# Pixels loaded in contraction order instead of transposed on the chip, in a fused patch-embedding, attention and ternary-MLP kernel

## The chip, the cores and the metric

The kernel runs on one core of a Trainium2 chip. Its time is the device time in microseconds (us); the median of three runs is 1924.59 us (1921.38 to 1924.67). TensorE (PE) multiplies matrices, its weight loads are a row of their own (PEld), VectorE (DVE), ScalarE (ACT) and GpSimd (POOL) do the rest, and SyncE (SP) issues the DMAs. Each engine works through its own list in order and waits on semaphores for the others.

## The reference

Inputs are 64 images of 3 x 224 x 224 float32 pixels and 64 texts of 32 rows of 256. What is computed, cut to what matters:

```python
patches = x.reshape(B, 3, 14, 16, 14, 16).transpose(0, 2, 4, 1, 3, 5).reshape(B, 196, 768)
h = patches @ W_embed + b_embed + pos_embed          # 196 tokens of 256
h = concatenate([h, txt], axis=1)                    # 228 tokens
q, k, v = heads(layernorm(h) @ Wq.T), heads(... Wk.T), heads(... Wv.T)   # 16 heads of 16
h = h + softmax(causal(q @ k.T / 4)) @ v @ Wo.T + bo
z = gelu(rms(layernorm(h)) @ ternary(w_up).T)        # 1024 wide
h = h + rms(z) @ ternary(w_down).T
```

## The kernel before

Images are worked on in pairs, 32 of them. A call of `step(t)` is called a pass here; there are 33, and then an ending written out by hand. Pass t works on four pairs at once: stage A (pair t) loads pixels, embeds them, normalizes, makes queries and keys; stage B (pair t-1) makes values, the causal scores by rows and their maxima; stage C (pair t-2) makes scores by columns, exponentials and the weighted values; stage D (pair t-3) does the output projection and the MLP. All four are live in passes 3 to 31. A pass has six rounds, k = 0 to 5, and each engine has the same skeleton: in each round `scores_rows` fills the four score banks of PSUM, VectorE takes maxima of them (`maxima_unit`, L1048 to L1064), `scores_columns` fills the same banks again, ScalarE takes their exponential (`exponential`, L742), and the next round follows. Between these two, "dense" work is laid into each round by hand.

All dense work shares three PSUM banks. The list `DENSE` names each piece in the order in which TensorE reaches it in a pass, and the place in it, modulo 3, is the bank. `emptied` (L210) looks back in the list for the last piece that used the same bank and returns the semaphore that says that this bank has been read; TensorE waits for it before it writes the piece. `released` names these semaphores: `v["mq"]` for the transposed maxima ("mt") once VectorE has folded them into the queries (`maxima_in_queries`, L1066, L1071), `v["h"]` for the transposed hidden rows ("ht") once `hidden` (L1076, L1084) has added the positions, `v["h2"]` for the projection ("o"), `a["km"]` and `a["q"]` for keys and queries ("qk"), `v["pix"]` for pixels.

The maxima of a pair are transposed in two halves by TensorE (`maxima_rows`, L573, L580): the second half at the end of round 5, folded in by VectorE in round 0 of the next pass, behind that round's maxima. The buffer `mx` has one copy, so that `maxima_unit` of round 3 waits until the first half has been transposed (`pe["mt"]`).

Pixels come from DRAM as rows of the image (84 partitions, two halves), are reordered by ScalarE (`reorder`, L697, L705), transposed on TensorE in 28 pieces of 84 x 84 elements into six dense bank uses (`pixels`, L363, L370), rounded to the high part by ScalarE (`pixels_hi`, L718) and subtracted for the low part by VectorE (`pixels_lo`, L1005), all per bank. `embed` (L374) multiplies high and low parts with the embedding weights.

## Time and profile before

| | |
|---|---|
| Median of 3 runs | 1924.59 us |
| Span of the profiled execution, first to last instruction | 1923.1 us |
| PE busy | 1847.9 us (96%) |
| PE weight loads busy | 1553.9 us (81%) |
| DVE busy | 1573.7 us (82%) |
| ACT busy | 1310.0 us (68%) |
| POOL busy | 732.6 us (38%) |
| DMA, share of 16 engines | 16.6% |
| Mean granted TensorE clock | 0.986 |

The profiled execution's span is 1.5 us under the median of the runs, which is taken as what lies around it. A matmul's duration holds its pipeline, so that back-to-back matmuls overlap: what one costs the stream is the distance from its start to the start of the next, not its duration. The same holds, to a tenth of a us, for VectorE and ScalarE. PEclk is the clock granted to TensorE, 1.00 for 2.4 GHz and 0.50 for 1.2 GHz.

### The profile page before, as it was taken

Reading aid. Unit: us, or ns where it says so; the run is one execution under the profiler, and the core shown is the slowest. Engines: PE = TensorE matmul, PEld = TensorE weight load, DVE = VectorE, ACT = ScalarE, POOL = GpSimd, SP = SyncE. Lnnn points to the kernel's source line nnn. Section 1 sums busy time; section 2 is a strip of 40 time slices with the busy share of each in tenths; the row PEclk is TensorE's granted clock in tenths of the full one; section 3 lists DMA queues with packets and bytes.
Section 4 is the critical chain, followed back from the end, with each engine's and each line's share of the span. In section 5 each row is a group of like instructions: output and inputs, shape, how many; then the busy total and the mean of one; then the engine's idle time right before and its main releaser. Section 6 shows DMA issues by size and latency. Waiting matters only on the chain.

```text
span 1923.1 us, 57163 instructions
## 1 busy us (share of the span) xinstructions
PE 1847.9 (96%) x24066; PEld 1553.9 (81%) x24066; DVE 1573.7 (82%) x2687; ACT 1310.0 (68%) x1920; POOL 732.6 (38%) x649
## 2 busy tenths in 40 slices
PE   5779999999999999999999999999999999999886
PEld 4668888888888888888888888888888888888765
DVE  4678888888888888888888888888888888888866
ACT  3447776676776677777677777667677767777643
POOL 1123433444333444333444343344433344434333
PEclk8899999999999999999999999999999999999988
DMA  5111112111112111112211111211111211111010
GB/s 143 30 45 33 54 54 57 53 39 45 44 53 58 53 52 40 35 52 58 56 54 39 34 54 53 57 53 43 43 41 53 58 52 55 40 33 41 29 36 25
DMA packets 66102, 93.54 MB, mean 49 GB/s; under 512 B 10082, under 2 KB 59718, under 8 KB 65592
## 3 DMA queue, kind: packets, MB, share of 16 engines
q1 hardware_dynamic: 65848, 89.90, 16.6%
q8 instruction: 191, 3.13, 0.7%
q14 instruction: 63, 0.52, 0.1%
HBM read 45.03 MB, written 14.94 MB: 31 GB/s over the span
## 4 chain that ended last, share of the span: by engine, by line
PE 89%; issue 3%; ACT 3%; DVE 3%; DMA 1%; POOL 1%; SPq 0%; POOLq 0%; ACTq 0%; DVEq 0%
PE dense L352 49%; PE score L352 23%; PE pvps L352 8%; PE dense L370 3%; PE dense L409 3%; PE dense L398 2%; PE dense L580 2%; ACT vp L784 1%; ACT pr L742 1%; DMA sq<-x 1%; DVE mx L1057 1%; POOL acc L1341 0%; ACT xn L791 0%; DVE pT_lo L1005 0%; DVE mx L1062 0%
## 5 line engine op out<-in xcount | busy, mean ns | idle before, releaser
L1329 POOL TENSOR_SCALAR_AFFINE_SELECT pr<-pr 114x1368 f32<-114x1368 f32 x190 | 253.0, 1332 | 514.6 <-ACT pr L742 514.5
L742 ACT ACTIVATE pr<-score 114x1824 f32<-114x1824 f32 x190 | 321.0, 1690 | 59.4 <-PE score L352 59.0
L1029 DVE TENSOR_TENSOR gl<-g 128x456 f16<-128x456 f32 x256 | 227.1, 935 | 19.8 <-ACT g L751 19.3
L1341 POOL TENSOR_TENSOR acc<-acc,sq 128x456 f32<-128x456 f32 x190 | 233.6, 1229 | 22.8
L1057 DVE TENSOR_REDUCE mx<-score 114x4 f32<-114x912 f32 x192 | 211.5, 1101 | 25.4 <-PE score L352 25.3
L352 PE MATMUL dense<-wdn,g 128*114 128x256 bf16 x992 | 228.5, 278 | 1.5 <-ACT g L751 1.1
L352 PE MATMUL dense<-wdn,gl 128*114 128x256 bf16 x992 | 223.2, 273 | 0.0
L352 PE MATMUL score<-qm,km 32*114 32x228 f32 (+1 forms) x4096 | 203.8, 324 | 15.9 <-DVE mx L1059 7.9
L352 PE MATMUL score<-km,qm 32*114 32x228 f32 (+1 forms) x4096 | 202.7, 323 | 7.0 <-ACT pr L742 7.0
L352 PEld LDWEIGHTS score<-qm,km 32*114 32x114 f32 x4096 | 156.9, 174 | 60.0 <-issue 50.7
L1015 DVE RECIPROCAL rs<-rs 128x228 f32<-128x228 f32 x128 | 200.4, 1565 | 4.4 <-DMA cxraw<-cxraw 4.4
L352 PEld LDWEIGHTS score<-km,qm 32*114 32x114 f32 x4096 | 155.9, 174 | 38.7 <-issue 16.0
L352 PE MATMUL pvps<-pr,vp 114*32 114x228 f32 x4048 | 174.7, 313 | 2.2 <-POOL pr L1329 1.7
L751 ACT ACTIVATE g<-dense 128x456 f32<-128x456 f32 x256 | 141.6, 553 | 26.0 <-PE dense L352 23.6
L352 PEld LDWEIGHTS pvps<-pr,vp 114*32 114x32 f32 x4048 | 110.2, 109 | 52.6 <-issue 6.3
L718 ACT ACTIVATE pT_hi<-dense 128x420 fp32r<-128x420 f32 (+1 forms) x192 | 90.9, 538 | 83.7 <-PE dense L370 83.4
L811 ACT ACTIVATE cxraw<-pvps 128x456 f32<-128x456 f32 x128 | 70.0, 547 | 111.3 <-PE pvps L352 111.2
L1005 DVE TENSOR_TENSOR pT_lo<-dense,pT_hi 128x420 fp32r<-128x420 f32 (+1 forms) x192 | 99.4, 559 | 55.5 <-ACT pT_hi L718 55.5
L352 PE MATMUL dense<-pT_hi,we_hi 128*128 128x392 f32 x384 | 141.4, 368 | 3.3 <-DVE pT_lo L1005 2.4
L1347 POOL TENSOR_TENSOR pw<-ve,exps 114x8 f32<-114x8 f32 x32 | 53.0, 1656 | 239.5 <-DVE ve L1245 239.5
L759 ACT ACTIVATE sq<-g 128x456 f32<-128x456 f32 x256 | 142.0, 582 | 3.2 <-POOL acc L1341 3.2
L352 PE MATMUL dense<-xT_hi,wup 128*128 128x456 f16 x512 | 141.5, 358 | 1.0 <-DVE xT_lo L1009 1.0
(145 smaller groups left out, 4540.6 us busy)
## 6 DMA issues: line engine op xcount, KB each, us to landing
pix<-x SPq DMA_DIRECT2D x32, 588.0 KB
sq<-x SPq DMA_DIRECT2D x32, 588.0 KB
rs<-cxraw SPq DMA_DIRECT2D x256, 57.0 KB, 2.0
cxraw<-cxraw SPq DMA_DIRECT2D x256, 57.0 KB, 2.0
out<-h SPq DMA_DIRECT2D x64, 228.0 KB
h<-txt SPq DMA_DIRECT2D x32, 64.0 KB, 4.7
km<-wqkvo SPq DMA_DIRECT2D x1, 1024.0 KB, 14.4
h<-w_upT SPq DMA_DIRECT2D x1, 1024.0 KB, 14.9
```

What stands on the lines that cost most here:

```text
L352: return nc.tensor.matmul(*args, **kw)
L718: act(dst, src, ACT.Copy).then_inc(a["pix"], 1)
L742: act(probs(pair, q), score[0:R, :, 0:4 * R], ACT.Exp, scale=float(HD) ** -0.5).then_inc(a["exp"], 1)
L751: act(g[:, m], bank_of("up", m)[:, 0:T2], ACT.Gelu).then_inc(a["gelu"], 1)
L759: act(sq[:, m % 4], g[:, m], ACT.Square).then_inc(a["sq"], 1)
L811: act(raw[:, k % 2].rearrange("p y s -> p (y s)"), pvps[:, 0:T2], ACT.Copy).then_inc(a["raw"], 1)
L1005: tt(lo, src, hi, ALU.subtract).then_inc(v["pix"], 1)
L1015: nc.vector.reciprocal(rs[:, k % 2], rs[:, k % 2]).then_inc(v["rs"], 1)
L1029: tt(gl[:, m], g[:, m], hi_view(g[:, m]), ALU.subtract).then_inc(v["gl"], 1)
L1057: nc.vector.tensor_reduce(mx[:, m, 1, x:128:32], score[0:R, :, 0:2 * R], AX.X, ALU.max)
L1329: nc.gpsimd.affine_select(out=blocks, in_=blocks, compare_op=ALU.is_ge, fill=0.0, base=0, pattern=[[0, 4], [0, n], [1, R]], channel_multip ...
L1341: tt(acc[:], sq[:, 0] if m == 1 else acc[:], sq[:, m % 4], ALU.add).then_inc(p["acc"], 1)
```

## The change

`kernel()` now lays the pixels out on the host so that DRAM holds, for each pair and half, 128 partitions (the contraction index) by 1176 values, and one DMA per half loads a tile `xin` as such. `reorder` and `pixels` are gone with their semaphores. ScalarE rounds and VectorE subtracts one half at a time, 128 x 1176 elements from SBUF to SBUF instead of six PSUM pieces of 420 or 336. The load of the next pair's half waits for `pixels_lo` of this one, and stands on SyncE behind `repack` of round 0 or 1. `DENSE` loses six "pix" entries and a spare moves to its end, so that nearly every piece gets another bank and another predecessor. Three pieces of dense work change rounds: the second `values` from round 3 to the end of round 0 (its copy on ScalarE from round 3 to round 1), the first `maxima_rows` from the end of round 2 to round 3 behind `hidden_rows`, and the first `maxima_in_queries` from round 2 to round 3, ahead of `hidden`.

```diff
-DENSE = [("o", 0), ("o", 1), ("v", 0), ("pix", 0), ("pix", 1), ("pix", 2), ("pix", 3), ("pix", 4),
-         ("emb", 0), ("pix", 5), ("x2t", 0), ("spare", 0), ("x2t", 1), ("up", 0), ("up", 1), ("up", 2), ("up", 3),
+DENSE = [("o", 0), ("o", 1), ("v", 0), ("v", 1), ("emb", 0), ("x2t", 0), ("x2t", 1), ("up", 0), ("up", 1),
...
+         ("mt", 0), ("dn", 0), ("ss", 0), ("dn", 1), ("xt", 0), ("xt", 1), ("qk", 0), ("qk", 1), ("qk", 2),
+         ("qk", 3), ("mt", 1), ("spare", 0)]
...
             def load_pixels(pair, ph):
-                half = slice(ph * PCOLS // 2, (ph + 1) * PCOLS // 2)
-                sp.dma_start(pixel_halves[ph], xp[bass.ds(pair * P**Rows 1.** Busy time by stretch: all passes with every stage; us, engines, PEclk, DMA.

```profile
143.28:1796.76 1653.48, 1651.65 (x21809) 1391.69 (x21808) 1402.61 (x2407) 1184.07 (x1741) 664.64 (x581) 1.00 0.17 48
```

**Rows 2.** Timeline, TensorE, start of a pass: start, busy us, engine, line, tiles.

```profile
941.51 0.55 PE L580 MATMUL dense<-ident,mx 114*128 114x114 f32 x4
...
941.99 1.05 PE L352 MATMUL score<-km,qm 32*114 32x228 f32 x24
...
943.31 0.37 PE L352 MATMUL dense<-wa_hi,ct_hi 128*114 128x256 f32 x1
...
944.11 0.28 PE L352 MATMUL dense<-wa_hi,ct_hi 128*114 128x256 f32 x1
```

**Rows 3.** Timeline, VectorE, the same start of a pass.

```profile
943.43 1.11 DVE L1057 TENSOR_REDUCE mx<-score 114x4 f32<-114x912 f32 x1 [0.44 <-PE score L352]
...
945.47 1.28 DVE L1071 SCALAR_TENSOR_TENSOR qm<-dense,spare,qm 128x456 f32<-128x456 f32 x2
...
946.67 1.28 DVE L1038 TENSOR_TENSOR h<-dense,h 114x512 f32<-114x512 f32 x2
```

**Rows 4.** Timeline, TensorE, pixel transposes in rounds 0 and 1.

```profile
950.12 1.47 PE L370 MATMUL dense<-ident,g 84*128 84x84 f32 x14
...
951.52 1.04 PE L352 MATMUL score<-km,qm 32*114 32x228 f32 x16
...
952.73 0.94 PE L370 MATMUL dense<-ident,g 84*128 84x84 f32 x10
...
953.47 0.42 PE L352 MATMUL dense<-pT_hi,we_hi 128*128 128x392 f32 x1
```

**Rows 5.** Timeline, VectorE, round 1, between the two maxima.

```profile
954.47 0.15 DVE L1105 TENSOR_TENSOR rm<-pw 114x4 f32<-114x4 f32 x1
...
955.35 1.10 DVE L1059 TENSOR_REDUCE mx<-score 114x4 f32<-114x912 f32 x1
```

**Rows 6.** Timeline, TensorE, round 3.

```profile
974.07 1.09 PE L398 MATMUL dense<-ident,hT 128*114 128x128 f32 x8
...
974.91 0.36 PE L352 MATMUL dense<-wa_hi,aT_hi 128*114 128x256 f32 x1
...
976.51 1.37 PE L352 MATMUL pvps<-pr,vp 114*32 114x228 f32 x32
...
977.81 1.05 PE L352 MATMUL score<-qm,km 32*114 32x228 f32 x24
...
978.79 0.32 PE L352 MATMUL dense<-wdn,g 128*114 128x256 bf16 x1
```

**Rows 7.** Timeline, VectorE, round 3.

```profile
974.76 1.10 DVE L1057 TENSOR_REDUCE mx<-score 114x4 f32<-114x912 f32 x1
...
975.78 1.10 DVE L1062 TENSOR_REDUCE mx<-score 114x8 f32<-114x912 f32 x1
...
976.79 1.27 DVE L1084 TENSOR_TENSOR h<-dense,posb 114x512 f32<-114x512 f32 x2
```

**Rows 8.** Groups by line, VectorE, both inputs in SBUF: busy, mean ns, idle before.

```profile
L962 DVE TENSOR_TENSOR we_lo<-km,we_hi 128x1536 fp32r<-128x1536 f32 x1 | 1.7, 1747 | 0.0
...
L970 DVE TENSOR_TENSOR wa_lo<-km,wa_hi 128x2048 fp32r<-128x2048 f32 x1 | 2.3, 2293 | 5.1 <-ACT wa_hi L831 5.1
```

**Rows 9.** Timeline, TensorE, two of four waits of 2.2 to 2.9 us.

```profile
106.07 0.51 PE L370 MATMUL dense<-ident,g 84*128 84x84 f32 x4 [2.85 <-DVE pT_lo L1005]
...
1848.52 1.01 PE L352 MATMUL score<-qm,km 32*114 32x228 f32 x8 [2.23 <-DVE mx L1062]
```

**Rows 10.** Busy time by stretch, behind two such waits: PEclk 0.50.

```profile
107.90:111.30 3.40, 3.40 (x29) 3.14 (x30) 0.79 (x2) 2.09 (x2) 0.00 (x0) 0.50 0.25 74
...
1824.90:1831.60 6.70, 6.01 (x60) 5.24 (x64) 5.30 (x7) 3.11 (x6) 5.46 (x5) 0.50 0.00 0
```

**Rows 11.** Chain of waits at the start: start us, us, what.

```profile
1.73 10.33 DMA sq<-x
...
17.57 3.31 PE dense L352 x9
```
, P**Rows 1.** Busy time by stretch: all passes with every stage; us, engines, PEclk, DMA.

```profile
143.28:1796.76 1653.48, 1651.65 (x21809) 1391.69 (x21808) 1402.61 (x2407) 1184.07 (x1741) 664.64 (x581) 1.00 0.17 48
```

**Rows 2.** Timeline, TensorE, start of a pass: start, busy us, engine, line, tiles.

```profile
941.51 0.55 PE L580 MATMUL dense<-ident,mx 114*128 114x114 f32 x4
...
941.99 1.05 PE L352 MATMUL score<-km,qm 32*114 32x228 f32 x24
...
943.31 0.37 PE L352 MATMUL dense<-wa_hi,ct_hi 128*114 128x256 f32 x1
...
944.11 0.28 PE L352 MATMUL dense<-wa_hi,ct_hi 128*114 128x256 f32 x1
```

**Rows 3.** Timeline, VectorE, the same start of a pass.

```profile
943.43 1.11 DVE L1057 TENSOR_REDUCE mx<-score 114x4 f32<-114x912 f32 x1 [0.44 <-PE score L352]
...
945.47 1.28 DVE L1071 SCALAR_TENSOR_TENSOR qm<-dense,spare,qm 128x456 f32<-128x456 f32 x2
...
946.67 1.28 DVE L1038 TENSOR_TENSOR h<-dense,h 114x512 f32<-114x512 f32 x2
```

**Rows 4.** Timeline, TensorE, pixel transposes in rounds 0 and 1.

```profile
950.12 1.47 PE L370 MATMUL dense<-ident,g 84*128 84x84 f32 x14
...
951.52 1.04 PE L352 MATMUL score<-km,qm 32*114 32x228 f32 x16
...
952.73 0.94 PE L370 MATMUL dense<-ident,g 84*128 84x84 f32 x10
...
953.47 0.42 PE L352 MATMUL dense<-pT_hi,we_hi 128*128 128x392 f32 x1
```

**Rows 5.** Timeline, VectorE, round 1, between the two maxima.

```profile
954.47 0.15 DVE L1105 TENSOR_TENSOR rm<-pw 114x4 f32<-114x4 f32 x1
...
955.35 1.10 DVE L1059 TENSOR_REDUCE mx<-score 114x4 f32<-114x912 f32 x1
```

**Rows 6.** Timeline, TensorE, round 3.

```profile
974.07 1.09 PE L398 MATMUL dense<-ident,hT 128*114 128x128 f32 x8
...
974.91 0.36 PE L352 MATMUL dense<-wa_hi,aT_hi 128*114 128x256 f32 x1
...
976.51 1.37 PE L352 MATMUL pvps<-pr,vp 114*32 114x228 f32 x32
...
977.81 1.05 PE L352 MATMUL score<-qm,km 32*114 32x228 f32 x24
...
978.79 0.32 PE L352 MATMUL dense<-wdn,g 128*114 128x256 bf16 x1
```

**Rows 7.** Timeline, VectorE, round 3.

```profile
974.76 1.10 DVE L1057 TENSOR_REDUCE mx<-score 114x4 f32<-114x912 f32 x1
...
975.78 1.10 DVE L1062 TENSOR_REDUCE mx<-score 114x8 f32<-114x912 f32 x1
...
976.79 1.27 DVE L1084 TENSOR_TENSOR h<-dense,posb 114x512 f32<-114x512 f32 x2
```

**Rows 8.** Groups by line, VectorE, both inputs in SBUF: busy, mean ns, idle before.

```profile
L962 DVE TENSOR_TENSOR we_lo<-km,we_hi 128x1536 fp32r<-128x1536 f32 x1 | 1.7, 1747 | 0.0
...
L970 DVE TENSOR_TENSOR wa_lo<-km,wa_hi 128x2048 fp32r<-128x2048 f32 x1 | 2.3, 2293 | 5.1 <-ACT wa_hi L831 5.1
```

**Rows 9.** Timeline, TensorE, two of four waits of 2.2 to 2.9 us.

```profile
106.07 0.51 PE L370 MATMUL dense<-ident,g 84*128 84x84 f32 x4 [2.85 <-DVE pT_lo L1005]
...
1848.52 1.01 PE L352 MATMUL score<-qm,km 32*114 32x228 f32 x8 [2.23 <-DVE mx L1062]
```

**Rows 10.** Busy time by stretch, behind two such waits: PEclk 0.50.

```profile
107.90:111.30 3.40, 3.40 (x29) 3.14 (x30) 0.79 (x2) 2.09 (x2) 0.00 (x0) 0.50 0.25 74
...
1824.90:1831.60 6.70, 6.01 (x60) 5.24 (x64) 5.30 (x7) 3.11 (x6) 5.46 (x5) 0.50 0.00 0
```

**Rows 11.** Chain of waits at the start: start us, us, what.

```profile
1.73 10.33 DMA sq<-x
...
17.57 3.31 PE dense L352 x9
```
), half]).then_inc(s_pix[ph], 16)
+                if began(pair - 1):
+                    sp.wait_ge(v["pix"], count(2, pair - 1, ph + 1))
+                    apart(sp)
+                sp.dma_start(xin[:, ph], x[pair, :, ph]).then_inc(s_pix[ph], 16)
...
                     if A and k == 1:
-                        pixels(t, 3)
-                        pixels(t, 4)
                         embed(t, 0, 0)
-                        pixels(t, 5)
...
                     if Bm and k == 3:
-                        values(t - 1, 1)
+                        maxima_rows(t - 1, 0)
...
                     if Bm and k == 0:
                         values(t - 1, 0)
-                    if A and k == 0:
-                        pixels(t, 0)
-                        pixels(t, 1)
-                        pixels(t, 2)
+                        values(t - 1, 1)
...
-                    if Bm and k == 2:
-                        maxima_rows(t - 1, 0)
...
+            def pixels_hi(pair, ph):
                 eng.wait_ge(s_pix[ph], count(16, pair, 16))
+                if ph == 0 and began(pair - 1):
+                    eng.wait_ge(pe["emb"], count(2, pair - 1, 2))
+                act(pT[0][:, ph], xin[:, ph], ACT.Copy).then_inc(a["pix"], 1)
...
+            def pixels_lo(pair, ph):
+                eng.wait_ge(a["pix"], count(2, pair, ph + 1))
+                tt(pT[1][:, ph], xin[:, ph], pT[0][:, ph].bitcast(F32), ALU.subtract).then_inc(v["pix"], 1)
...
-                    if Bm and k == 2:
-                        maxima_in_queries(t - 1, 1 - u, 0)
                     if Cc and k == 2:
                         collect(t - 2, 1)
+                    if Bm and k == 3:
+                        maxima_in_queries(t - 1, 1 - u, 0)
```

TensorE at the start of a pass, from the last rows of the first scores to the projection's first two groups (`wa_hi,ct_hi` and its like, six matmuls a group). Before:

```order
L352 MATMUL score<-cmask,idm 114x3x18 x4
L352 MATMUL dense<-wa_hi,ct_hi 114x256 [waits a_q,v_ct]
L352 MATMUL dense<-wa_hi,ct_lo 114x256
L352 MATMUL dense<-wa_lo,ct_hi 114x256
L352 MATMUL dense<-wa_hi,ct_hi 114x256
L352 MATMUL dense<-wa_hi,ct_lo 114x256
L352 MATMUL dense<-wa_lo,ct_hi 114x256
L352 MATMUL dense<-wa_hi,ct_hi 114x256 [waits a_km]
L352 MATMUL dense<-wa_hi,ct_lo 114x256
```

And in the changed kernel:

```order
L320 MATMUL score<-cmask,idm 114x3x18 x4
L320 MATMUL dense<-wa_hi,ct_hi 114x256 [waits a_km,v_ct]
L320 MATMUL dense<-wa_hi,ct_lo 114x256
L320 MATMUL dense<-wa_lo,ct_hi 114x256
L320 MATMUL dense<-wa_hi,ct_hi 114x256
L320 MATMUL dense<-wa_hi,ct_lo 114x256
L320 MATMUL dense<-wa_lo,ct_hi 114x256
L320 MATMUL dense<-wa_hi,ct_hi 114x256 [waits v_mq]
L320 MATMUL dense<-wa_hi,ct_lo 114x256
```

The six matmuls are the same; the second group, whose bank was last read by the copy of keys (`a_km`), now waits for `v_mq`, the folding of the second half of the maxima into the queries, since "mt" 1 is now the piece before "o" 1 in its bank.

TensorE in round 3, behind the scores by rows. Before, `hT` are the hidden rows, and the values follow them:

```order
L352 MATMUL score<-cmask,idm 114x3x18 x4
L398 MATMUL dense<-ident,hT 114x128 [waits a_emb,a_gelu]
L398 MATMUL dense<-ident,hT 114x128 x3
L398 MATMUL dense<-ident,hT 82x128 [waits v_mq]
L398 MATMUL dense<-ident,hT 82x128 x3
L352 MATMUL dense<-wa_hi,aT_hi 114x256 [waits a_emb]
L352 MATMUL dense<-wa_hi,aT_lo 114x256
```

And in the changed kernel, where the transposes of the maxima (`mx`) stand there and the weighted values (`pvps`) follow:

```order
L320 MATMUL score<-cmask,idm 114x3x18 x4
L355 MATMUL dense<-ident,hT 114x128 [waits a_emb,a_gelu]
L355 MATMUL dense<-ident,hT 114x128 x3
L355 MATMUL dense<-ident,hT 82x128 [waits a_gelu]
L355 MATMUL dense<-ident,hT 82x128 x3
L537 MATMUL dense<-ident,mx 128x114 [waits a_emb,v_max]
L537 MATMUL dense<-ident,mx 128x114 x3
L320 MATMUL pvps<-pr,vp 32x228 [waits a_raw,p_mask]
L320 MATMUL pvps<-pr,vp 32x228 x3
```

The four transposes of the maxima moved behind the scores of round 3, the values moved away to round 0.

VectorE at the same place, from the last low part of the MLP (`gl`) to the addition of the positions (`h`). Before:

```order
L1029 TENSOR_TENSOR gl<-g 128x456 [waits a_gelu] x7
L1071 SCALAR_TENSOR_TENSOR qm<-dense,spare,qm 128x2x228 [waits pe_mt]
L1071 SCALAR_TENSOR_TENSOR qm<-dense,spare,qm 128x2x228
L1015 RECIPROCAL rs<-rs 128x228 [waits s_cx1]
L1018 TENSOR_TENSOR cxraw<-cxraw,rs 128x228 [waits v_rs]
L1057 TENSOR_REDUCE mx<-score 114x4 [waits pe_mt,pe_s]
L1062 TENSOR_REDUCE mx<-score 114x8
L1084 TENSOR_TENSOR h<-dense,posb 114x512 [waits s_out,pe_ht]
```

And in the changed kernel:

```order
L949 TENSOR_TENSOR gl<-g 128x456 [waits a_gelu] x7
L935 RECIPROCAL rs<-rs 128x228 [waits s_cx1]
L938 TENSOR_TENSOR cxraw<-cxraw,rs 128x228 [waits v_rs]
L977 TENSOR_REDUCE mx<-score 114x4 [waits pe_mt,pe_s]
L982 TENSOR_REDUCE mx<-score 114x8
L991 SCALAR_TENSOR_TENSOR qm<-dense,spare,qm 128x2x228 [waits pe_mt]
L991 SCALAR_TENSOR_TENSOR qm<-dense,spare,qm 128x2x228
L1004 TENSOR_TENSOR h<-dense,posb 114x512 [waits s_out,pe_ht]
```

The two operations that fold the maxima into the queries (`qm`) went from ahead of the two maxima (`mx`) to behind them and ahead of `h`; the first maximum waits for `pe_mt` in both, but that signal now comes from round 3.

## Rows read from the trace of the kernel before

**Rows 1.** Busy time by stretch: all passes with every stage; us, engines, PEclk, DMA.

```profile
143.28:1796.76 1653.48, 1651.65 (x21809) 1391.69 (x21808) 1402.61 (x2407) 1184.07 (x1741) 664.64 (x581) 1.00 0.17 48
```

**Rows 2.** Timeline, TensorE, start of a pass: start, busy us, engine, line, tiles.

```profile
941.51 0.55 PE L580 MATMUL dense<-ident,mx 114*128 114x114 f32 x4
...
941.99 1.05 PE L352 MATMUL score<-km,qm 32*114 32x228 f32 x24
...
943.31 0.37 PE L352 MATMUL dense<-wa_hi,ct_hi 128*114 128x256 f32 x1
...
944.11 0.28 PE L352 MATMUL dense<-wa_hi,ct_hi 128*114 128x256 f32 x1
```

**Rows 3.** Timeline, VectorE, the same start of a pass.

```profile
943.43 1.11 DVE L1057 TENSOR_REDUCE mx<-score 114x4 f32<-114x912 f32 x1 [0.44 <-PE score L352]
...
945.47 1.28 DVE L1071 SCALAR_TENSOR_TENSOR qm<-dense,spare,qm 128x456 f32<-128x456 f32 x2
...
946.67 1.28 DVE L1038 TENSOR_TENSOR h<-dense,h 114x512 f32<-114x512 f32 x2
```

**Rows 4.** Timeline, TensorE, pixel transposes in rounds 0 and 1.

```profile
950.12 1.47 PE L370 MATMUL dense<-ident,g 84*128 84x84 f32 x14
...
951.52 1.04 PE L352 MATMUL score<-km,qm 32*114 32x228 f32 x16
...
952.73 0.94 PE L370 MATMUL dense<-ident,g 84*128 84x84 f32 x10
...
953.47 0.42 PE L352 MATMUL dense<-pT_hi,we_hi 128*128 128x392 f32 x1
```

**Rows 5.** Timeline, VectorE, round 1, between the two maxima.

```profile
954.47 0.15 DVE L1105 TENSOR_TENSOR rm<-pw 114x4 f32<-114x4 f32 x1
...
955.35 1.10 DVE L1059 TENSOR_REDUCE mx<-score 114x4 f32<-114x912 f32 x1
```

**Rows 6.** Timeline, TensorE, round 3.

```profile
974.07 1.09 PE L398 MATMUL dense<-ident,hT 128*114 128x128 f32 x8
...
974.91 0.36 PE L352 MATMUL dense<-wa_hi,aT_hi 128*114 128x256 f32 x1
...
976.51 1.37 PE L352 MATMUL pvps<-pr,vp 114*32 114x228 f32 x32
...
977.81 1.05 PE L352 MATMUL score<-qm,km 32*114 32x228 f32 x24
...
978.79 0.32 PE L352 MATMUL dense<-wdn,g 128*114 128x256 bf16 x1
```

**Rows 7.** Timeline, VectorE, round 3.

```profile
974.76 1.10 DVE L1057 TENSOR_REDUCE mx<-score 114x4 f32<-114x912 f32 x1
...
975.78 1.10 DVE L1062 TENSOR_REDUCE mx<-score 114x8 f32<-114x912 f32 x1
...
976.79 1.27 DVE L1084 TENSOR_TENSOR h<-dense,posb 114x512 f32<-114x512 f32 x2
```

**Rows 8.** Groups by line, VectorE, both inputs in SBUF: busy, mean ns, idle before.

```profile
L962 DVE TENSOR_TENSOR we_lo<-km,we_hi 128x1536 fp32r<-128x1536 f32 x1 | 1.7, 1747 | 0.0
...
L970 DVE TENSOR_TENSOR wa_lo<-km,wa_hi 128x2048 fp32r<-128x2048 f32 x1 | 2.3, 2293 | 5.1 <-ACT wa_hi L831 5.1
```

**Rows 9.** Timeline, TensorE, two of four waits of 2.2 to 2.9 us.

```profile
106.07 0.51 PE L370 MATMUL dense<-ident,g 84*128 84x84 f32 x4 [2.85 <-DVE pT_lo L1005]
...
1848.52 1.01 PE L352 MATMUL score<-qm,km 32*114 32x228 f32 x8 [2.23 <-DVE mx L1062]
```

**Rows 10.** Busy time by stretch, behind two such waits: PEclk 0.50.

```profile
107.90:111.30 3.40, 3.40 (x29) 3.14 (x30) 0.79 (x2) 2.09 (x2) 0.00 (x0) 0.50 0.25 74
...
1824.90:1831.60 6.70, 6.01 (x60) 5.24 (x64) 5.30 (x7) 3.11 (x6) 5.46 (x5) 0.50 0.00 0
```

**Rows 11.** Chain of waits at the start: start us, us, what.

```profile
1.73 10.33 DMA sq<-x
...
17.57 3.31 PE dense L352 x9
```

136 lines of the change are left out of this document (41 added, 95 removed), and 2 rows, old and new, of the table DENSE.

## The prediction

> **What bounds the kernel now.** I read the page's shares first, then busy time by stretch, then the timelines of TensorE and VectorE through one pass, and last the waits on TensorE. The stretch from the end of pass 2 to the end of pass 31 holds the 29 passes with all four stages [rows 1]. It is 1653.48 us long, so a pass takes 57.02 us, and TensorE is busy for 1651.65 us of it at clock 1.00. The reader should see that there is no idle time on TensorE at all: inside these passes every other engine is early, VectorE included, which is busy for 85% of the stretch. A us taken off TensorE's stream is a us gained for as long as that stays so. How early the others are is what the change uses up, so what follows compares, at each place where TensorE will now arrive at a wait, when it arrives and when the other engine is done.
>
> **What is removed.** Per pass 28 transposes go. Fourteen of them take 1.40 us of the stream (950.12 to 951.52) and ten 0.74 (952.73 to 953.47); the last four at the same rate 0.38 [rows 4]. Sum 2.53 us a pass. ScalarE loses two reorderings and six small copies and gains two copies of 1176 columns; it was not late before and is not afterwards. If all of this came through, a pass would be 54.5 us. The values' move from round 3 to round 0 and that of the maxima's transposes cost TensorE nothing in themselves, since the same matmuls stand elsewhere.
>
> **What is added, wait by wait.** I take a pass in the order of its rounds; "arrives" is TensorE without the new waits.
>
> 1. Projection, second group. TensorE starts the projection at 943.31 and its seventh matmul, the first of the second group, at 944.11, 0.80 us later [rows 2]. In the new list this group's bank was last used by the second half of the transposed maxima, so that it waits for both operations that fold them into the queries. Those stand on VectorE behind the two maxima of round 0, which can't begin before the scores do end: the first maximum starts at 943.43, 0.44 us of idle time before it put down to the scores, so VectorE has no earlier start in it. The folding starts at 945.47 and takes 1.28 us, to 946.75 [rows 3], 3.44 us behind the start of the projection; 0.05 for the signal makes 3.49. The wait is 3.49 - 0.80 = 2.7 us a pass. Queued behind it on TensorE are the rest of the projection, the weighted values and the scores by columns; nothing runs in its place. The residual on VectorE waits for the projection, and so begins later too, but its next customer on TensorE (the second values, whose bank it frees) is some 5 us away.
>
> 2. Round 1. From the scores to the scores by columns there are 1.70 us of embedding and 1.30 of weighted values, 3.00, where before 14 transposes stood as well. VectorE needs 0.12 to start, 1.02 for the first maximum (the spacing of rows 7), 0.88 for five small operations (954.47 to 955.35) and 1.10 for the second [rows 5], 3.17 with its signal: a wait of 0.17. Behind it VectorE subtracts the second pixel half, and the second embedding waits for that.
>
> The price of this subtraction is not in the trace: before, it reads PSUM. Two subtractions with both inputs in SBUF are: 1536 columns in 1747 ns, 2048 in 2293 [rows 8], which is 1.066 ns a column and 0.11 fixed, so 1176 columns take 1.36 us. Lower bound: two thirds of that if its shape ran faster, 0.9; upper bound 2.3, the 2048 columns of the same rows. I take 1.36. It ends 0.12 + 1.02 + 0.88 + 1.01 + 1.36 + 0.05 = 4.44 behind the scores, TensorE arrives at 3.17 + 0.98 = 4.15: a wait of 0.3, between 0 and 1.2. The first half's subtraction, at the end of round 0, has over 1.5 us of slack in front of its embedding and costs nothing.
>
> The Trainium skill, "SBUF — State Buffer" (Who interferes with whom), says that a VectorE instruction with two SBUF inputs and a GpSimd instruction that reads SBUF lock each other out for a whole instruction. By it the new subtraction could also stand still behind a mask of GpSimd, where the old one, reading PSUM, could not. By that rule its upper bound of 2.3 us would be the nearer one and the sum 0.9 us a pass more; by the rows it is 0, and none of them shows such a pair. In round 1 no mask is due between two exponentials, and I add nothing.
>
> 3. Round 3. The scores end and TensorE transposes hidden rows (974.07 to 974.91, 0.84) and now the maxima (0.48 by 941.51 to 941.99 [rows 2]); then come 1.30 of weighted values (976.51 to 977.81) and 0.98 of scores by columns (to 978.79) [rows 6]. Before, 1.60 of values stood there too, and the transposes of the maxima were done a round earlier. VectorE may not start its maxima of this round before those transposes have left the buffer: 0.22 behind them (a transpose ends that long after its successor starts), then 1.02 and 1.10 [rows 7], 0.05 for the signal: 2.39, where TensorE arrives at the scores by columns after 1.30. Wait 1.1 us. Then VectorE folds the first half of the maxima, 1.20 (945.47 to 946.67 [rows 3]), and adds the positions, 0.68 of the 1.27 for two [rows 7]; only this frees the bank of the first down projection. It is done at 0.22 + 2.03 + 1.20 + 0.68 + 0.05 = 4.18; TensorE arrives at 2.39 + 0.98 = 3.37. Wait 0.8 us. Together 1.9, and nothing hides it, since VectorE itself sits idle until the transposes come.
>
> 4. Rounds 2, 4 and 5: same pieces, banks read by the same engines as before; no wait.
>
> 5. The clock. Waits of 0.17, 0.3, 1.1, 0.8 and 2.7 us come into a stream that had none. In the trace's start and end TensorE has four waits of 2.2 to 2.9 us (the first and the last in [rows 9]); three of the four are followed by a stretch at clock 0.50, twice 3.4 us and once 6.7 [rows 10]. At half speed the stream loses half of such a stretch, 1.7 or 3.4. Three in four times the mean of 2.3 is 1.7 us a pass for the projection's wait; I take 1.5, since part of each stretch passes while TensorE has to wait anyhow. Bounds: 0, and 3.4. The Trainium skill, "TensorE: Matmul & The Clock Gate" (Why this matters for your kernels), warns only of idle gaps longer than any of these; by it this term would be 0, which is the first rival. The trace disagrees with it in three cases of four.
>
> **The sum.** A full pass: -2.53 + 2.7 + 0.17 + 0.3 + 1.9 = +2.55 us, 29 times, +74. The clock: 29 x 1.5 = +43. Start: the first embedding matmul stands at 17.57, 5.5 us behind the landing of the second pixel half (1.73 + 10.33 [rows 11]), with ScalarE's reordering and the transposes between; now a copy and a subtraction do, and the embedding weights set it: -5. Passes 1 and 2, half filled and slowed by weight preparation on VectorE: -2, between -7 and +4. The first pass of the end, with no pixels but with the projection's wait and that for the maxima: +4. Span 1923.1 + 74 + 43 - 5 - 2 + 4 = 2037; 1.5 lies around it: 2039 us, 114 above the median of 1924.6.
>
> **Rivals.**
> - The clock stays up. Waits as worked out, term 5 gone: 2039 - 43 = 1996. For it: one of the four long waits before left the clock alone, and the projection and what follows it are dense. Against: the other three [rows 10]. Chance 0.23.
> - The clock falls in nearly every pass and for longer, or the pair of waits in round 3 brings it down too: 29 x (1.7 + 1.0) more than in the first rival, or the subtraction runs into GpSimd: 2060 to 2095. Chance 0.14.
> - Round 3 costs little, as VectorE has its maxima earlier than I think, and only the projection's wait is real: it cancels the transposes, 29 x (2.7 + 0.2 - 2.53) = +11 and the ends -3: 1932 without the clock's term. Chance 0.04.
> - Faster: the other side. The bank of the second projection group is free when TensorE gets there, and round 3 likewise. This needs the folding done 2.7 us earlier in round 0, hence the maxima of round 0 ahead of their scores' end; it decides from a VectorE delay of 0.8 us downwards, where the rows show 3.4. Then 29 x -2.53 - 7 = -80: 1844. Chance 0.03, for an error in my reading of who waits for whom.
>
> **How the numbers follow.** The forecast has a chance of 0.56, its own range 2015 to 2062. Range for 8 in 10: 1985 to 2080, which takes in the first rival and half of the second, and leaves out the last two. 0.2% is about what a measurement of this kernel can tell from no change. Faster 0.03, within it 0.01, slower 0.96.
>
> **What would show each step.** No transposes from pixels and a subtraction of 128 x 1176 at 1.36 us on VectorE. In the waits, TensorE's projection put down to VectorE's folding of the maxima, some 30 times, 2.7 us each; scores by columns put down to maxima 29 times at 1.1; the down projection put down to the addition of the positions at 0.8; the pixel embedding at 0.3. Busy time by stretch: TensorE near 90% in the full passes, passes of 60 to 62 us, and a mean granted clock of 0.90 to 0.96 with falls to 0.50 behind the projection's wait; 0.98 or more would mean the first rival. What would prove me wrong: a pass below 57 us, or no idle time ahead of the seventh projection matmul.

## The result, and the profile after

The changed kernel takes 2063.06 us (median of 4 runs, 2061.18 to 2065.46), the kernel before 1924.63 (4 runs, 1921.38 to 1925.02): ratio 1.0727, 95% interval [1.0714, 1.0741], 138 us slower. The profiled execution took 2063.84 us, with a span of 2061.7. The forecast was 2039 us with a range of 1985 to 2080: the time lies 24 us above the forecast and inside the range, but 1 us above the forecast's own narrower range of 2015 to 2062. (In the diff of the section on the change, rows of the trace stand twice in the place of the name `PROWS`. The line is `sp.dma_start(pixel_halves[ph], xp[bass.ds(pair * PROWS, PROWS), half]).then_inc(s_pix[ph], 16)`. Below, rows of the trace are set as tables, with their numbers as the trace has them.)

The page of the changed kernel, busy time and share of the span: TensorE 1828.4 us (89%), its weight loads 1515.0 (73%), VectorE 1601.5 (78%), ScalarE 1181.9 (57%), GpSimd 770.7 (37%); mean granted clock 0.964, before 0.986.

TensorE was a stream without gaps in the full passes [rows 1]; it is now idle in a tenth of the span (busy 1632.39 us of the 1791.01 of the full passes). Busy time by stretch (us, then TensorE, its weight loads, VectorE, ScalarE, GpSimd, PEclk, DMA), the 29 full passes of the changed kernel:

```profile
133.97:1924.98 1791.01, 1632.39 (x20997) 1355.21 (x20996) 1429.36 (x2291) 1067.89 (x1567) 701.67 (x581) 0.98 0.14 44
```

Behind waits of the projection there are stretches at clock 0.50. Two of them are 383.30 to 386.70 (TensorE busy for 2.78 of 3.40 us, PEclk 0.50) and 506.20 to 513.00 (6.17 of 6.80 us, PEclk 0.50). A mean pass takes 1791.01 / 29 = 61.76 us, against 57.02. Measured from one pass to the next, ten of the twelve passes without a fall of the clock take 60.83 to 60.86 us (the other two 59.83 and 61.08), those with 3.4 us at 0.50 take 62.1 to 62.4, and three with 6.8 us take 63.6. Who waited for whom in the changed kernel:

| waits | for | us in total | times | longest |
|---|---|---|---|---|
| TensorE, `dense L320` | VectorE, `qm L991` | 75.2 | 31 | 2.5 |
| VectorE, `mx L977` | TensorE, `dense L537` | 57.8 | 32 | 4.6 |
| TensorE, `score L320` | VectorE, `mx L982` | 37.6 | 35 | 2.4 |
| TensorE, `dense L320` | VectorE, `aT_lo L929` | 29.0 | 28 | 1.0 |
| TensorE, `dense L320` | VectorE, `h L1004` | 21.6 | 29 | 0.7 |

Lines 1, 3 and 5 are the waits of items 1 and 3 of the prediction, once per pass, and line 2 is VectorE idle in round 3 until TensorE has issued the moved transposes. Line 4 was forecast by nobody: the queries of round 5 wait for the low part of the normalised rows. The same waits in one pass, from the timeline of TensorE; the first two rows are the projection's first matmul and the seventh, which starts its second group:

| start | us | engine, line | operation | idle before, released by |
|---|---|---|---|---|
| 937.59 | 0.35 | TensorE, L320 | `dense<-wa_hi,ct_hi` 128*114 x1 |  |
| 940.95 | 0.37 | TensorE, L320 | `dense<-wa_hi,ct_hi` 128*114 x1 | 2.42, VectorE `qm L991` |
| 973.90 | 1.05 | TensorE, L320 | `score<-qm,km` 32*114 x24 | 0.98, VectorE `mx L982` |
| 975.70 | 0.32 | TensorE, L320 | `dense<-wdn,g` 128*114 x1 | 0.74, VectorE `h L1004` |
| 990.24 | 0.48 | TensorE, L320 | `dense<-aT_hi,wa_hi` 128*128 x1 | 1.04, VectorE `aT_lo L929` |

In [rows 2] the matmul that now starts with 2.42 us of idle time followed without any, and so did the scores by columns and the down projection of [rows 6]. Who delays the last one is seen on the two engines that work ahead of it. VectorE of the changed kernel in that pass:

| start | us | engine, line | operation | idle before, released by |
|---|---|---|---|---|
| 978.86 | 0.63 | VectorE, L1166 | `accl<-acc` 128x456 x1 |  |
| 979.85 | 1.36 | VectorE, L1018 | `nb<-mv,rstd` 114x4 x1 | 0.37, GpSimd `rstd L1285` |
| 987.33 | 1.53 | VectorE, L938 | `cxraw<-cxraw,rs` 128x228 x1 |  |

GpSimd of the changed kernel, its causal masks:

| start | us | engine, line | operation | idle before, released by |
|---|---|---|---|---|
| 979.79 | 1.41 | GpSimd, L1244 | `pr<-pr` 114x1368 x1 |  |
| 987.19 | 1.42 | GpSimd, L1244 | `pr<-pr` 114x1368 x1 | 2.79, ScalarE `pr L674` |

The same operations on VectorE before:

| start | us | engine, line | operation | idle before, released by |
|---|---|---|---|---|
| 981.74 | 1.84 | VectorE, L1251 | `accl<-acc` 128x456 x1 |  |
| 983.50 | 0.15 | VectorE, L1098 | `nb<-mv,rstd` 114x4 x1 |  |
| 989.76 | 0.40 | VectorE, L1018 | `cxraw<-cxraw,rs` 128x228 x1 |  |

and the two masks on GpSimd before:

| start | us | engine, line | operation | idle before, released by |
|---|---|---|---|---|
| 981.29 | 1.80 | GpSimd, L1329 | `pr<-pr` 114x1368 x1 |  |
| 990.35 | 1.42 | GpSimd, L1329 | `pr<-pr` 114x1368 x1 | 3.50, ScalarE `pr L742` |

Each VectorE operation that has both inputs in SBUF and starts under a mask ends 0.0 to 0.5 us behind the mask's end (981.21 to 981.20, 988.86 to 988.61; before, 983.58 to 983.09; likewise in all full passes of both kernels), whatever its own size; four columns then cost 1.36 us. VectorE pays for one such meeting in both kernels (`accl` before, `nb` after). The second one, at the normalising multiplication `cxraw`, is new: 1.5 us for 0.40 in 26 of the 29 full passes and 1.2 in two more, since the next mask now begins at 987.19, ahead of it; before, that mask began when the multiplication was done (990.35 and 990.16). In the one full pass of the changed kernel in which this multiplication takes 0.40 us, the one from 1430.57, the wait for `aT_lo` is missing and the pass takes 59.83 us, although `nb` is as long there as elsewhere.

### The profile page after: what moved, and what is told of

It is laid out like the page before. It is cut to its first block, busy times and chain, and to the rows that moved or that the text cites. A ratio compares the mean times of both kernels' runs of the same rounds, so it can differ in the third digit from the quotient of the medians.

```text
span 2061.7 us, 55019 instructions
## 1 busy us (share of the span) xinstructions
PE 1828.4 (89%) x23170; PEld 1515.0 (73%) x23170; DVE 1601.5 (78%) x2559; ACT 1181.9 (57%) x1728; POOL 770.7 (37%) x649
## 4 chain that ended last, share of the span: by engine, by line
PE 43%; DVE 22%; issue 13%; POOL 12%; ACT 9%; DMA 0%; POOLq 0%; SPq 0%; DVEq 0%; ACTq 0%
PE dense L320 27%; PE score L320 11%; POOL acc L1256 7%; DVE mx L977 4%; DVE mx L979 3%; ACT pr L674 3%; ACT sq L691 3%; PE pvps L320 3%; ACT g L683 2%; DVE rs L935 2%; DVE cxraw L938 2%; DVE qm L991 2%; POOL rstd L1285 2%; DVE pT_lo L925 2%; DVE mx L982 2%
## 5 line engine op out<-in xcount | busy, mean ns | idle before, releaser
L1244 POOL TENSOR_SCALAR_AFFINE_SELECT pr<-pr 114x1368 f32<-114x1368 f32 x190 | 243.7, 1282 | 500.9 <-ACT pr L674 500.9
L674 ACT ACTIVATE pr<-score 114x1824 f32<-114x1824 f32 x190 | 321.0, 1689 | 92.6 <-PE score L320 92.2
L977 DVE TENSOR_REDUCE mx<-score 114x4 f32<-114x912 f32 x192 | 211.8, 1103 | 155.0 <-PE score L320 97.2
L320 PE MATMUL dense<-wdn,g 128*114 128x256 bf16 x992 | 228.4, 278 | 23.0 <-DVE h L1004 21.6
L320 PE MATMUL score<-qm,km 32*114 32x228 f32 (+1 forms) x4096 | 203.5, 324 | 51.1 <-DVE mx L982 35.3
L320 PEld LDWEIGHTS score<-qm,km 32*114 32x114 f32 x4096 | 157.5, 174 | 99.2 <-DVE mx L982 52.9
L320 PE MATMUL dense<-wdn,gl 128*114 128x256 bf16 x992 | 223.2, 273 | 0.0
L320 PE MATMUL score<-km,qm 32*114 32x228 f32 (+1 forms) x4096 | 204.1, 325 | 9.1 <-ACT pr L674 6.7
L1262 POOL TENSOR_TENSOR pw<-ve,exps 114x8 f32<-114x8 f32 x32 | 83.7, 2617 | 324.7 <-DVE ve L1160 324.7
L320 PEld LDWEIGHTS score<-km,qm 32*114 32x114 f32 x4096 | 157.1, 175 | 43.0 <-ACT pr L674 15.0
L320 PE MATMUL pvps<-pr,vp 114*32 114x228 f32 x4048 | 180.5, 320 | 3.3 <-POOL pr L1244 2.9
L320 PE MATMUL dense<-wa_hi,ct_hi 128*114 128x256 f32 x256 | 90.5, 353 | 77.4 <-DVE qm L991 75.2
L320 PEld LDWEIGHTS pvps<-pr,vp 114*32 114x32 f32 x4048 | 113.0, 112 | 62.3 <-issue 20.2
L320 PE MATMUL dense<-pT_hi,we_hi 128*128 128x392 f32 x384 | 142.3, 370 | 17.1 <-DVE we_lo L886 10.0
L320 PEld LDWEIGHTS dense<-wdn,g 128*114 128x114 bf16 x992 | 131.0, 132 | 33.2 <-DVE h L1004 26.7
L699 ACT ACTIVATE qm<-dense,pmask 128x456 f32<-128x456 f32 x128 | 75.0, 641 | 128.2 <-PE dense L320 128.1
L723 ACT ACTIVATE xn<-h,nb,rstd 114x256 f32<-114x256 f32 x128 | 66.5, 590 | 139.9 <-DVE nb L1018 139.9
```

What stands on the lines that cost most here:

```text
L320: return nc.tensor.matmul(*args, **kw)
L674: act(probs(pair, q), score[0:R, :, 0:4 * R], ACT.Exp, scale=float(HD) ** -0.5).then_inc(a["exp"], 1)
L699: act(qm[:, par, u, m], bank_of("qk", 2 * m)[:, 0:T2], ACT.Copy, scale=pmask[:, par:par + 1]).then_inc(a["q"], 1)
L723: act(dst[:, j * D:j * D + D], src[:, j * D:j * D + D], ACT.Identity, bias=bias[:, j:j + 1], scale=scale[:, j:j + 1]).then_inc(s_out_, 1)
L977: nc.vector.tensor_reduce(mx[:, m, 1, x:128:32], score[0:R, :, 0:2 * R], AX.X, ALU.max)
L1244: nc.gpsimd.affine_select(out=blocks, in_=blocks, compare_op=ALU.is_ge, fill=0.0, base=0, pattern=[[0, 4], [0, n], [1, R]], channel_multip ...
```

## The experiments

All are timed against the kernel before on the same chip (1922.7 to 1924.1 us in each group). "After" is the changed kernel at 2063.1. Pass lengths are those of passes without a fall of the clock.

**1. The bank of the second projection group.** One entry of `DENSE` moves, the unused one, so that ("o", 1) no longer follows ("mt", 1) in the rotation of three.

```
-  ... ("qk", 2), ("qk", 3), ("mt", 1), ("spare", 0)]
+  ... ("qk", 2), ("qk", 3), ("spare", 0), ("mt", 1)]
```

> The changed kernel with one edit: in DENSE the spare entry stands ahead of ("mt", 1) instead of behind it, so that the second group of the projection finds a bank last read by the copy of keys, not one that waits for the folding of the maxima. Theory (bank): the projection wait (2.42 us idle, 2.64 us of stream a pass) goes, and with it every fall of the clock inside the full passes; the other waits stay. A full pass is 58.2 us, the time 1957 us (1950 to 1970). Rival (the time comes back at the next wait, VectorE being what really paces a pass): over 2000 us. If only the clock keeps falling, by the waits of round 3: 1980.

Measured: 1993.8 us, 1.0358 [1.0343, 1.0373], pass 59.65. The projection's wait is gone, and so are the falls of the clock behind it (one is left in the full passes, behind round 3's pair of waits); but the rotation puts another wait in its place, which I had not looked for (timeline of TensorE, this kernel):

| start | us | engine, line | operation | idle before, released by |
|---|---|---|---|---|
| 912.54 | 0.58 | TensorE, L536 | `dense<-ident,mx` 114*128 x4 | 1.17, ScalarE `qm L698` |

The maxima's transposes now take the bank of ("qk", 2), which ScalarE still has to read out (`qm L698`). The time lies between the expectation and its rival of over 2000 us. So the edit was made once more with the unused entry where both neighbours have time:

```
-  ... ("x2t", 0), ("x2t", 1), ("up", 0), ... ("qk", 3), ("mt", 1), ("spare", 0)]
+  ... ("x2t", 0), ("x2t", 1), ("spare", 0), ("up", 0), ... ("qk", 3), ("mt", 1)]
```

> The changed kernel with one edit in DENSE: the spare stands between ("x2t", 1) and ("up", 0). The first try at this edit put it ahead of ("mt", 1), where the transposes of the maxima then found the bank of the last queries and waited 1.16 us a pass for their copy. Now both the projection and those transposes find a bank that is free, as in the kernel before. Theory (banks alone make the projection's wait): 59.65 - 1.17 = 58.5 us a pass, 1959 us (1950 to 1967). Rival (the time comes back elsewhere): 1980 or more.

Measured: 1951.4 us, 1.0143 [1.0126, 1.0160], pass 58.30. That one place in a list is worth 2063.1 - 1951.4 = 112 us: 29 x 2.54 = 74 of the wait itself, 26 of clock (the full passes together are within 0.7 us of 29 x 58.30; the two falls in them stand behind round 3's pair of waits) and 14 behind the last full pass (122.8 us instead of 136.7).

**2. The transposes of the maxima back in round 2** (`maxima_rows` on TensorE, `maxima_in_queries` on VectorE, and their entry ahead of the second embedding's).

```
-  if Bm and k == 3: maxima_rows(t - 1, 0)        # and maxima_in_queries on VectorE
+  if Bm and k == 2: maxima_rows(t - 1, 0)        # likewise
```

> The changed kernel with the transposes of the first half of the maxima back at the end of round 2 on TensorE and their folding back in round 2 on VectorE; ("mt", 0) stands ahead of ("emb", 1) in DENSE; the projection still waits for the folding. Theory (waits in their places): the waits of 1.05 and 0.82 us in round 3 go, and VectorE is early enough that the one of 1.0 us ahead of the queries goes too: 2.9 us a pass, pass 57.9 us without a clock fall, 1975 us (1965 to 1990). If the queries' wait has a cause of its own it stays: 2005.

Measured: 2003.3 us, 1.0408 [1.0393, 1.0424], pass 58.35. Round 3's pair of waits goes down to one of 0.47, the queries' wait goes too in 27 of the 29 full passes, and the projection's stays at 75.0 us in 31. (The moved entry also gives the first down projection another bank, behind ("emb", 1), so this run does not tell how much of its wait was the folding; experiment 7 does.) In those 27 passes the late `cxraw` is back at 0.40 us, while `nb` stays at 1.36; in the two where the wait is still 1.0 us it takes 1.4 and 1.6: the multiplication under its mask is what the queries waited behind. The pass lost 2.49 us, 0.45 less than expected, and 24 of the 29 projection waits are now followed by a fall of the clock, which costs 42 us in all instead of 27; each of the two is about half of the 28 us that the expectation missed by. That the time lies near the 2005 us of the other reading, in which the queries' wait stays, is chance: that wait went.

**3. Both edits**, first with the unused entry in its first place, then in the second.

```
-  ... ("emb", 1), ("ht", 0), ("ht", 1), ("mt", 0), ... ("mt", 1), ("spare", 0)]     # rounds as in experiment 2
+  ... ("mt", 0), ("emb", 1), ("ht", 0), ("ht", 1), ... ("spare", 0), ("mt", 1)]     # second kernel: behind ("x2t", 1)
```

> Both edits: the spare ahead of ("mt", 1), and the first half of the maxima transposed and folded in round 2. Theory (the waits are independent and add up): a full pass of 55.2 us, 1868 us (1860 to 1880), faster than the kernel before by 2.9%. Rival (VectorE paces, or the host layout has a cost of its own): 1900 or more.

Measured: 1923.5 us (10 runs), 0.9995 [0.9986, 1.0005]. It missed its 1868 by 55 us, and like the first kernel of experiment 1 by the same 1.16 us for ScalarE (31 times), with 0.34 more in round 1 and the 0.46 that is left in round 3.

> Both edits, with the spare between ("x2t", 1) and ("up", 0). Theory: 57.17 - 1.17 = 56.0 us a pass, 1888 us (1880 to 1896), 1.9% faster than before; waits left: 0.34 and 0.14 in round 1, 0.45 in round 3. Rival (VectorE paces the pass): no change against 1923.

Measured: 1878.8 us, 0.9769 [0.9755, 0.9784], pass 55.82, faster than before, and 1 us below the expected range. Once the two waits are gone, 1.20 of the 2.53 us of the removed transposes arrive; smaller waits in rounds 1 and 3 (0.34, 0.14 and 0.45 us idle) hold back most of the rest.

**4. The layout alone**, with the rounds as before: both edits above, and the second half of the values back in round 3 (on TensorE and in `value_rows`). Again with the first and the second place of the unused entry.

```
-  if Bm and k == 0: values(t - 1, 0); values(t - 1, 1)
+  if Bm and k == 0: values(t - 1, 0)
+  if Bm and k == 3: values(t - 1, 1)             # value_rows(t - 1, 1 - u, 1) from round 1 to 3 too
```

> The layout alone: pixels loaded in contraction order, but every other piece of dense work in the round where the kernel before had it (second values in round 3, first maxima in round 2), with the spare ahead of ("mt", 1) so that the banks are released as before. Theory (the loss is all in the new distribution, none in the layout): 55.5 us a pass, with a new wait of 0.4 us at the start of round 1 for the exponential of round 0, 1878 us (1865 to 1890). Rival (the subtraction from SBUF or the loads cost more than the transposes saved): 1925 or more.

Measured: 1945.9 us, 1.0107 [1.0092, 1.0122], pass 58.11. The time is the rival's (1925 or more), but 43 us of it go back to the place of the unused entry, as the second kernel shows: TensorE waits here 1.17 us a pass for `qm L699`, as in the first kernel of experiment 1.

> The layout alone, with the spare between ("x2t", 1) and ("up", 0): every bank is released by what released it before. Theory (the 1.17 us at the transposed maxima was the spare's place; what is left are waits of 0.36, 0.68, 0.57 and 0.14 us in rounds 0 and 1, three of which come from the new subtraction and from GpSimd standing still behind it): 56.95 us a pass, 1910 us (1903 to 1916), 0.7% faster than before. Rival (the subtraction costs more than the transposes): 1925 or more.

Measured: 1903.1 us, 0.9892 [0.9877, 0.9907], pass 56.76. Of the 2.53 us only 0.26 arrives. Three waits of TensorE in round 1 lengthen its stream by 2.06 us, counted from start to start as in the kernel before, and one of 0.14 us ahead of the second embedding by 0.22; its timeline:

| start | us | engine, line | operation | idle before, released by |
|---|---|---|---|---|
| 933.45 | 1.04 | TensorE, L319 | `score<-km,qm` 32*114 x16 | 0.36, ScalarE `pr L674` |
| 937.23 | 1.37 | TensorE, L319 | `pvps<-pr,vp` 114*32 x32 | 0.69, GpSimd `pr L1244` |
| 939.16 | 1.05 | TensorE, L319 | `score<-qm,km` 32*114 x24 | 0.56, VectorE `mx L979` |

GpSimd in the same stretch:

| start | us | engine, line | operation | idle before, released by |
|---|---|---|---|---|
| 933.09 | 2.71 | GpSimd, L1262 | `pw<-ve,exps` 114x8 x1 | 7.94, VectorE `ve L1160` |
| 935.76 | 1.41 | GpSimd, L1244 | `pr<-pr` 114x1368 x1 |  |

and VectorE:

| start | us | engine, line | operation | idle before, released by |
|---|---|---|---|---|
| 932.91 | 1.38 | VectorE, L925 | `pT_lo<-xin,pT_hi` 128x1176 x1 |  |
| 935.83 | 1.36 | VectorE, L1025 | `rm<-pw` 114x4 x1 |  |

In the kernel before, the same power:

| start | us | engine, line | operation | idle before, released by |
|---|---|---|---|---|
| 950.27 | 1.65 | GpSimd, L1347 | `pw<-ve,exps` 114x8 x1 | 7.93, VectorE `ve L1245` |

It goes both ways. The new subtraction `pT_lo` reads SBUF twice and holds up GpSimd's power `pw`, 2.71 us where it took 1.65 before; the mask comes later by that, and then holds up VectorE's `rm` of four columns.

**5. The lock taken out of round 0.** In experiment 3's second kernel VectorE forms the pixels' low part ahead of the second moments, and GpSimd masks ahead of the power; then the same two swaps in the layout alone.

```
-  second_moments(t - 3); pixels_lo(t, 0)         # VectorE, round 0
+  pixels_lo(t, 0); second_moments(t - 3)
-  variance_powers(t - 3); causal(...)            # GpSimd, round 0
+  causal(...); variance_powers(t - 3)
```

> As both2, and in round 0 VectorE subtracts the first pixel half ahead of the residual and the moments instead of behind them, and GpSimd takes the mask of round 0 ahead of the powers of the variance. Theory (lock: a VectorE instruction with two SBUF inputs and a GpSimd instruction stop each other; the powers took 2.7 us instead of 1.65 since the subtraction ran at their start, and the mask and the scale behind them were late): the powers are back at 1.65 us, the wait ahead of the scores by columns in round 1 falls from 0.34 to 0.17 us or less; 55.8 us a pass, 1882 us (1874 to 1890), 4 to 8 us below both2. Rival (the powers are slow for another reason): they stay at 2.7 us, and the time is that of both2 or, with the residual later, more.

Measured: 1874.7 us (1870.7 to 1878.2), 0.9744 [0.9727, 0.9762], pass 55.57, the fastest kernel of this study, 49 us below the one before (1923.4 on the same chip). `pw` is back at 1.65. From both edits without the swaps it is 4 us, with intervals that touch; the pass is 0.25 us shorter. Its full passes, 131.14 to 1745.92, are 1614.78 us long with TensorE busy for 1591.48 of it at clock 1.00: 23 us of idle time are left.

> The layout alone in the old rounds with the spare bank between the text pairs' and the up projection's entries (measured at 1903.1 us), and in round 0 two operations swapped: DVE forms the pixels' low part ahead of the second moments instead of behind them, and GpSimd masks the probabilities ahead of raising the variances to their powers. Theory (the 0.69 us that TensorE waits for the masked probabilities and 0.3 of the 0.56 us that it waits for DVE's maxima in round 1 come from the subtraction lying over the power, which makes it 2.71 us instead of 1.65): the power is back at 1.65 us, these waits go, a full pass takes 55.7 us instead of 56.77 and the time is 1903 - 29 x 1.05 = 1872 us, 1865 to 1880, so that the new rounds are not needed for the gain. Rival (the maxima and factors that follow the power on DVE now come later, since the mask stands ahead of the power): the wait for the masked probabilities goes, that for the maxima by columns grows by about 0.7 us, time 1895 to 1910.

Measured: 1897.4 us, 0.9868 [0.9852, 0.9885], pass 56.48: the rival (1895 to 1910), not the theory's 1872. Timeline of GpSimd, then of TensorE:

| start | us | engine, line | operation | idle before, released by |
|---|---|---|---|---|
| 986.81 | 1.42 | GpSimd, L1244 | `pr<-pr` 114x1368 x1 | 8.35, ScalarE `pr L674` |
| 988.40 | 1.65 | GpSimd, L1262 | `pw<-ve,exps` 114x8 x1 | 0.17, VectorE `ve L1160` |
| 992.22 | 1.05 | TensorE, L319 | `score<-qm,km` 32*114 x24 | 1.05, VectorE `mx L979` |

The lock is gone and the masked values with it, but the power now ends at 990.05, VectorE's factors wait for it, and the maxima behind them make TensorE wait 1.05 instead of 0.56.

**6. The lock taken out of round 3 of the changed kernel.** GpSimd masks ahead of the power `rstd`.

```
-  tt(rstd1[:], ve1[:], exps[:, 0], ALU.pow) ...; causal(pair, gi)     # GpSimd, round 3
+  causal(pair, gi); tt(rstd1[:], ve1[:], exps[:, 0], ALU.pow) ...
```

> The changed kernel with one edit: in round 3 GpSimd masks the probabilities ahead of the power for the norm's factors instead of behind it, so that no mask lies over the small DVE operation nb (from mv and rstd). Theory (GpSimd and a DVE operation with two SBUF inputs exclude each other): the mask runs from about 976.8 of the pass shown instead of 979.79, nb falls from 1.36 us to 0.16, everything behind it on DVE comes 1.2 us earlier, the wait of the queries in round 5 for aT_lo (1.04 us, 28 passes, 29 us in all) goes, a pass without a fall of the clock takes 59.8 us instead of 60.84; time 2063 - 29 = 2034 us, 2020 to 2042. Rival 1 (nb is long because it waits for the powers of GpSimd themselves): nb stays at 1.36 us and the time at 2063. Rival 2 (the queries wait for something else that comes last there, such as the low-order part of the normalised rows from ScalarE): nb falls to 0.16, the wait stays within 0.2 us and the time at 2058 to 2063.

Measured: 2041.7 us, 1.0609 [1.0593, 1.0625], pass 59.73. GpSimd of this kernel:

| start | us | engine, line | operation | idle before, released by |
|---|---|---|---|---|
| 969.50 | 1.42 | GpSimd, L1244 | `pr<-pr` 114x1368 x1 | 1.96, ScalarE `pr L674` |
| 971.05 | 1.33 | GpSimd, L1288 | `rstd<-ve,exps` 114x4 x1 |  |
| 979.75 | 1.42 | GpSimd, L1244 | `pr<-pr` 114x1368 x1 | 4.00, ScalarE `pr L674` |

and its VectorE:

| start | us | engine, line | operation | idle before, released by |
|---|---|---|---|---|
| 972.41 | 0.16 | VectorE, L1018 | `nb<-mv,rstd` 114x4 x1 | 0.36, GpSimd `rstd L1288` |
| 978.68 | 0.40 | VectorE, L938 | `cxraw<-cxraw,rs` 128x228 x1 |  |

No arithmetic was changed, only the order on another engine, and `nb` is short in all full passes, and so is the `cxraw` ahead of the queries; the queries' wait is gone from the list. That the masks lengthened them, and through them made the queries wait, is shown. Both rivals of this run fall. The 8 us missing from the expectation are the clock: the same 2.42 us wait is here followed by a fall in 26 of 29 passes (17 in the changed kernel), 40 us in all instead of 27.

**7. `hidden` ahead of the folding in round 3.**

```
-  maxima_in_queries(t - 1, 1 - u, 0); hidden(t, hs, 0); hidden(t, hs, 1)     # VectorE
+  hidden(t, hs, 0); hidden(t, hs, 1); maxima_in_queries(t - 1, 1 - u, 0)
```

> The changed kernel with one edit: in round 3 DVE does `hidden` (h from dense and posb, 1.27 us) ahead of `maxima_in_queries` (qm, 1.28 us) instead of behind it. Theory (as forecast, the down projection waits for `hidden` alone): its wait of 0.74 us in 29 passes, 21.6 us in all, goes; nothing is late for the queries' maxima, since the scores that want them come a round later; time 2063 - 21 = 2042 us, 2035 to 2050. Rival (something behind waits for qm in the same round, or the clock's falls change with the order): the scores by columns or the projection behind them wait up to 1.2 us longer in each pass and the time stays at 2063 or goes up to 2090.

Measured: 2049.6 us, 1.0656 [1.0638, 1.0673], pass 60.05. The down projection's wait is gone and nothing stands in its place, 0.79 us a pass as theory had it; but falls now follow 28 of the 29 projection waits and cost 39 us, so that of 23 us 14 arrive. The queries' wait is 1.03 us as before, though the multiplication ahead of it takes only 0.86 us here: it starts later under the mask and ends at 984.49, 0.24 us behind the mask's end at 984.25, just as in the changed kernel (988.86 and 988.61). The mask's end sets the wait, not how long the multiplication stood still.

**8. The longest wait left in the fastest kernel**, 0.45 us in round 3: the collection of transposed probabilities `collect(t - 2, 1)` moves from round 2 to round 3 on VectorE, behind the maxima.

```
-  if Cc and k == 2: collect(t - 2, 1)            # VectorE
+  if Cc and k == 3: collect(t - 2, 1)            # behind low_sums, ahead of context_lo
```

> Both edits with the spare bank between the text pairs' and the up projection's entries, the low parts of the pixels ahead of the second moments in round 0 and GpSimd's mask ahead of the variances' powers in round 0 (measured at 1874.7 us), and now the transposed probabilities' collection moved on DVE from round 2 to round 3, behind the maxima, so that round 3's maxima are free of it. Theory (the one wait left in a full pass, 0.45 us of TensorE in round 3 for DVE's maxima, is an effect of that collection ahead of them): the wait goes, a pass takes 55.1 us instead of 55.58, time 1861 us, 1856 to 1868. Rival (the collection is then late for the product with the values or for the context's low part): a wait of 0.3 to 1 us appears in that round and the time is 1870 to 1890.

Measured: 1902.6 us, 0.9886 [0.9871, 0.9901], pass 56.62, above the ranges of theory and rival. The wait in round 3 goes as expected, a new one of 0.41 stands before the scores by columns of the round after, and the queries' wait of round 5 is back. VectorE, GpSimd and TensorE of this kernel:

| start | us | engine, line | operation | idle before, released by |
|---|---|---|---|---|
| 968.02 | 0.98 | VectorE, L937 | `cxraw<-cxraw,rs` 128x228 x1 |  |
| 967.35 | 1.41 | GpSimd, L1242 | `pr<-pr` 114x1368 x1 |  |
| 978.67 | 0.48 | TensorE, L319 | `dense<-aT_hi,wa_hi` 128*128 x1 | 1.02, VectorE `aT_lo L928` |

The moved multiplication falls under a mask; over the run 60 of 128 are longer than 1.3 times 0.40, against 4 in the kernel it was made from. Neither of them had named the lock, though five experiments had shown it.

**The change taken apart.** The kernels form a ladder: the layout alone gives 1903.1 - 1924.6 = -21.5 us; the values' move to round 0 another 1878.8 - 1903.1 = -24.3; the maxima's transposes in round 3 cost 1951.4 - 1878.8 = +72.6; the place of the unused bank 2063.1 - 1951.4 = +111.7. Together +138.5. The steps hold in this order; with the projection's wait in place, the maxima's transposes in round 3 cost 2063.1 - 2003.3 = 59.8.

## Why the prediction was right, and where it was not

The cause was forecast: the gain of the transposes is eaten by new waits of TensorE for VectorE in round 0 and round 3. The terms, as wall time of one pass without a fall against one of before:

| step | forecast | measured |
|---|---|---|
| item 1, projection's second group | +2.7 | +2.64 |
| item 2, scores by columns; second embedding | +0.17; +0.3 | +0.17; +0.22 |
| item 3, scores by columns; down projection | +1.1; +0.8 | +1.05; +0.82 |
| item 4, rounds 2, 4 and 5 | 0 | +1.11 (queries) |
| item 1, first group (waits for the keys) | not named | +0.14 |
| transposes gone | -2.53 | -2.53 |
| rest | 0 | +0.2 |
| full pass | +2.55 | +3.82 |

- **Item 4 failed**: "Rounds 2, 4 and 5: same pieces, banks read by the same engines as before; no wait." The pieces are the same, but round 3 holds VectorE up, so that it comes to them later against GpSimd than before and then stands still for a mask. 29 x (3.82 - 2.55) = 37 us of the sum are missing, some 30 of them in this wait. The sentence that none of the rows shows such a pair was true of the rows that I had picked and false of the trace of the kernel before: `accl`, at 981.74, took 1.84 us under the mask of 981.29 (0.63 in the changed kernel, outside a mask), and three of the `gl` (128 x 456, both inputs in SBUF) from 967.46 on took 1.25, 1.58 and 1.59 us in turn with GpSimd's `acc`, where the five ahead of them took 0.62 or 0.63 each. The rule that I set aside in item 2, of the Trainium skill, "SBUF — State Buffer" (Who interferes with whom), holds: the measured pairs agree with it in both directions. It did not strike where I looked for it, at the price of the subtraction (1.37 to 1.38 us, forecast 1.36), but where the subtraction falls on GpSimd's power (1.65 to 2.71), and in operations that the change never touched.
- **Item 5 was mis-sized.** The full passes lose 1791.0 - 29 x 60.84 = 27 us to the clock, forecast 43. A fall follows 17 of the 29 waits of 2.42 us, forecast three in four; with one of 3.4 us the pass is 1.2 to 1.5 longer, with 6.8 us 2.8. None follows round 3's waits. The mean granted clock is 0.964, just above the 0.90 to 0.96 given as a sign. The share does not follow from the wait's length, as experiments 2, 6 and 7 show: the same wait of 2.42 us was followed by a fall in 24, 26 and 28 passes of 29 and cost 39 to 42 us, the forecast's size. The four long waits that the three in four was taken from leave out one of 2.40 us at 14.99, which ended before the first record of the clock. The first rival, which the Trainium skill's "TensorE: Matmul & The Clock Gate" (Why this matters for your kernels) would have given, falls; the measurement decides.
- **Start and end.** Start and passes 1 and 2: -9.3 (143.28 to 133.97), forecast -7. The end: 136.7 us behind the last full pass, before 1923.1 - 1796.76 = 126.3, so +10.4, forecast +4. It is the projection's wait and its falls there: the second kernel of experiment 1, which lacks that wait alone, needs 122.8.
- The sum: 37 - 16 - 2 + 6 = 25 us above the forecast span of 2037, as measured (2061.7). Two of the errors, in item 4 and in item 5, ran against each other: that they partly cancel is luck, as the sum would else have been 41 us short.
- **Rivals.** The pass that keeps its clock (1996) falls by 17 falls in 29. The second named "the subtraction runs into GpSimd" and stood at 2060 to 2095; the measured time lies at its lower edge and just outside the forecast's own 2015 to 2062, but with the clock falling more rarely than forecast and not in "nearly every pass". The mechanism named there was present, though at other instructions, so this rival was nearer to the truth in that point than the forecast. The third (1932) falls with round 3's waits of 0.98 and 0.74 us, the fourth (1844) with the one of 2.42.

## What to carry to other kernels

When an operation's input moves from PSUM to SBUF, or work moves by a us or two, lay the timelines of VectorE and GpSimd over each other for the whole pass and mark each pair of a two-SBUF-input operation and a GpSimd operation; a tiny one under a mask cost nearly as much as the mask here (1.36 us for 1.41). In a rotation of banks, read for every entry who used the bank last: one unused entry was worth 69 us here when it moved by one place (2063.1 to 1993.8) and 112 us when it moved by 22 (to 1951.4). And where a stream had no gap, price a new wait of 2.4 us with the clock that may fall behind it, as a range from nothing to half of the stretch at the lower level.

## What the runs showed of the hardware that I had not expected

- The mutual exclusion is whole, it hits the smallest operations hardest, and it depends on who is first: `nb` with 4 columns 0.15 to 1.36 us, `cxraw` 0.40 to 1.53, `rm` 0.16 to 1.36, and GpSimd's `pw` 1.65 to 2.71 when VectorE's subtraction was under way. Reciprocals, batch statistics and operations with one input in PSUM kept their times beside a mask.
- In both kernels of experiment 5 a `TENSOR_SCALAR` with one SBUF input, `ve` of four columns, took 0.5 to 1.1 us instead of 0.17 under a mask and ended with it.
- Behind one and the same wait of 2.42 us TensorE's clock fell from 2.4 to 1.2 GHz (PEclk 1.00 to 0.50) in 17 passes of 29 in one kernel and in 28 in another that differs by two swapped operations on VectorE. The kernels without such a wait, with gaps of up to 1.17 us in each pass, kept the higher level through all their full passes but for three falls, one in the first and two in the second kernel of experiment 1, all behind the pair of 0.98 and 0.74 us. In the end of the kernel before, a wait of 1.87 us at 1864.25 was followed by 6.8 us at the lower level, with shorter waits close by; one of 1.87 at 128.53 was not. What decides it between 1.17 and 2.42 us stays open.
- A fall does not begin at a fixed distance from its wait: in the runs above it begins between 0.7 us ahead of the wait's end and 1.5 us behind it. In experiment 7 the 28 falls begin 61.44 us apart (198.42, 259.86, 321.30 and on), in passes of 61.40 to 61.47 us; in the changed kernel they are mostly 61.4 or 122.9 us apart, in passes of 60.8 to 63.6. So when a wait comes seems to count besides how long it is, which no run here tested.
